# Tile-by-tile attention in a decoder kernel on eight cores, without filler matmuls from the attention on

## What was changed

Self attention is cut by tile. The row scores of tile 0 (both heads' pairs at once) come first, mixed with a few of tile 1; the row maxima go out in five groups (two of tile 0 with four pairs each, three of tile 1) in place of four. Turned scores and weighing are done first for tile 0 (`near_turned`, `near_weigh`, four groups), then for tile 1 (`turned_scores`, `weigh`, eight and four). Tile 0 then goes through its cross attention and its nine experts; the steps of tile 1 are put between them. The order of the experts is all of tile 0, then all of tile 1, with the hidden activations two ahead in place of three. Some PSUM banks, buffers and semaphores are regrouped, some copies move from ScalarE to VectorE, and all `keep_warm` calls from `scores` on are gone; those before stay. The core of the diff:

```diff
-STEPS = [(0, 0), (1, 0)] + [(e + 2 * (1 - u), u) for e in range(SLICES - 2) for u in (0, 1)] + [(SLICES - 2, 1), (SLICES - 1, 1)]
-LEAD = 3
+STEPS = [(e, u) for u in (0, 1) for e in range(SLICES)]
+LEAD = 2
+GROUPS = ((0, 0, 4), (0, 4, 4), (1, 0, 4), (1, 4, 2), (1, 6, 2))
 # ScalarE, after the exponents
+            context_weights(0)
+            exponents(NPAIR - 1)
+            context_rows(0)
             act.preload_act_table(ACT.Silu)
+            turned_x5(0)
...
             hidden(0)
             hidden(1)
+            gate_half(0)
             hidden(2)
             hidden(3)
             hidden(4)
+            act.preload_act_table(ACT.Exp)
+            context_weights(1)
+            act.preload_act_table(ACT.Silu)
+            hidden(5)
+            context_rows(1)
+            hidden(6)
+            turned_x5(1)
+            hidden(7)
+            hidden(8)
             gate_half(1)
-            for n in range(5, len(STEPS)):
+            for n in range(9, len(STEPS)):
                 hidden(n)
 # VectorE
+            live(0, POOL_QUADS)
+            row_maxima(18, 19)
+            values_of(0)
+            parts_of_maxima(3, lambda: row_maxima(20), nothing)
+            weighed(0)
+            row_maxima(21)
+            turned_weighed(0)
+            row_maxima(22)
+            self_stats(0)
+            row_maxima(23)
+            norm_apply(4, 0, (0,), residual, x4)
+            parts_of_maxima(4, nothing, nothing)
+            turned_x4(0)
+            context_scores(0)
+            live(1, 6)
             attended_rows(0)
+            live(1, 7)
+            dve.wait_ge(res_ps[4], 1)
+            norm_stats(5, (0,), residual)
+            values_of(1)
+            norm_apply(5, 0, (0,), residual, x5)
...
 # TensorE
+            def near_turned(g):
+                if g == 0:
+                    pe.wait_ge(v_sb, 1)
+                else:
+                    pe.wait_ge(exp_done[0], g)
+                pe.wait_ge(appended, 32 * (g // 2 + 1))
+                for t in range(2):
+                    for i in range(2):
+                        for par in range(2):
+                            lo = i * NEAR_WIDTH + t * P
+                            last = mmul(bank[4 + par][:, lo:lo + P - t * OWN], stack_k[at(par, 3), 2 * g + i, t * P:(t + 1) * P],
+                                        stack_q[at(par, 3), 2 * g + i, t * OWN:P], start=True, stop=True)
+                last.then_inc(st_ps[0], 1)
+            def near_weigh(g):
+                hg, s = divmod(g, 2)
...
+                for t in range(2):
+                    for j in range(4):
+                        last = mmul(bank[VALUES][32 * j:32 * j + 32, hg * P + t * OWN:(hg + 1) * P], vpad[:, t, 4 * g + j],
+                                    prob0[:, g % 2, j % 2, j // 2, t * P:t * P + P - t * OWN],
+                                    start=s == 0 and t == 0, stop=s == 1 and t == 1)
+                last.then_inc(pv_done[0], 1)
...
-            pe.wait_ge(mT_sb, 1)
-            keep_warm(2, 6)
             turned_scores(0)
-            keep_warm(1, 7)
...
-            keep_warm(5, 0)
+            pe.wait_ge(exp_done[0], 4)
+            turn_values(0)
+            scores(21)
+            maxima(3)
+            pe.wait_ge(kv_blk, 3)
+            turned_scores(1)
+            turn_weighed(0)
+            scores(22)
+            attended(0)
+            scores(23)
+            weigh(0)
+            turned_scores(2)
+            turned_scores(3)
+            turn_x4(0)
+            maxima(4)
+            score_context(0)
+            turned_scores(4)
+            weigh(1)
+            turned_scores(5)
+            pe.wait_ge(mT_sb, len(GROUPS))
+            turned_scores(6)
+            weigh(2)
             turn_weights(0)
+            turned_scores(7)
             weigh_context(0)
-            keep_warm(2, 0)
             turn_rows(0)
+            weigh(3)
             project_context(0)
+            turn_values(1)
             turn_x5(0)
+            turn_weighed(1)
             pe.wait_ge(experts_loaded, 16 * 3)
             pe.wait_ge(x5T_sb, 1)
             expand(0)
+            gate(0)
+            attended(1)
+            expand(1)
+            down(0)
+            expand(2)
+            turn_x4(1)
+            down(1)
+            expand(3)
+            score_context(1)
...
+            expand(8)
             turn_x5(1)
+            down(7)
+            pe.wait_ge(x5T_sb, 2)
             gate(1)
-            for n in range(LEAD, len(STEPS)):
+            for n in range(9, len(STEPS)):
                 expand(n)
-                down(n - LEAD + 1)
+                down(n - 1)
```

More of the change, by code:

```diff
@@ L443, in _, with live @@
             arrived(pool, "pack_sel")
[L444 to L452, removed]
+            def live(u, n):
+                pool.wait_ge(exp_done[u], n + 1)
+                bits = diagonals(u, n).bitcast(I32)
+                pool.tensor_tensor(bits, bits, live_as(live_bits.bitcast(I32), u), ALU.mult).then_inc(live_pool[u], 1)
+            for g in range(POOL_QUADS):
+                live(0, g)
+            live(1, 0)
+            live(1, 1)
+            rstd_of(4, 0, slice(0, 1))
+            for n in range(2, POOL_PAIRS):
+                live(1, n)
+            rstd_of(5, 0, slice(0, 1))
+            rstd_of(4, 1, slice(1, 2))
+            rstd_of(5, 1, slice(1, 2))
+            for u in range(NU):
+                rstd_of(6, u, slice(u, u + 1))
         @block.scalar
@@ L617, in _ @@
             stacked_k(4)
+            stacked_q(2)
+            stacked_k(5)
+            stacked_k(6)
+            stacked_q(3)
+            stacked_k(7)
+            maxima(0)
             act.wait_ge(v_ps, 1)
@@ L622, in _ @@
                     last = do(vpad[:, :, h:h + 4, HD * s:HD * s + HD],
-                              tiles(bank[6])[:, :, h * HD:(h + 4) * HD].rearrange("p t (h d) -> p t h d", d=HD), ACT.Copy)
+                              tiles(bank[4])[:, :, h * HD:(h + 4) * HD].rearrange("p t (h d) -> p t h d", d=HD), ACT.Copy)
             last.then_inc(v_sb, 1)
[L625 to L629, removed]
+            near_exponents(0)
@@ L630, in _ @@
+            near_exponents(1)
+            maxima(1)
+            near_exponents(2)
+            maxima(2)
+            near_exponents(3)
             exponents(0)
-            maxima(1)
-            stacked_q(3)
+            maxima(3)
             exponents(1)
-            maxima(2)
             exponents(2)
-            exponents(3)
-            maxima(3)
-            for n in range(4, NPAIR):
+            maxima(4)
+            for n in range(3, NPAIR - 1):
                 exponents(n)
-            act.wait_ge(attT_ps, 1)
@@ L641, in _ @@
[L641 to L660, removed]
+            def context_weights(u):
+                act.wait_ge(cs_sub, u + 1)
+                do(pc[u], pc[u], ACT.Exp).then_inc(cp_ready, 1)
@@ L661, in _, with context_rows @@
                 for half in range(2):
                     act.wait_ge(cpT_ps, 2 * u + half + 1)
-                    do(pT[:, 2 * half:2 * half + 2, u * P:(u + 1) * P], tiles(bank[6 * u + half][:, 0:2 * P]),
+                    do(pT[:, 2 * half:2 * half + 2, u * P:(u + 1) * P], tiles(bank[(FIRST, SECOND)[half][u]][:, 0:2 * P]),
                        ACT.Copy).then_inc(cpT_sb, 1)
+            def context_rows(u):
+                act.wait_ge(coT_ps, u + 1)
+                do(catt[:, u * P:(u + 1) * P], bank[SECOND[u]][:, 0:P], ACT.Copy).then_inc(co_ready, 1)
@@ L888, in _, with row_maxima @@
             V.tensor_copy(stack_q[:, 0], bank[1][:, 0:Q]).then_inc(q_sb, 1)
-            def row_maxima(g, first, end):
-                for k in range(first, end):
-                    n = 6 * g + k
+            def row_maxima(*which):
+                for n in which:
+                    u, p, s = SCORES[n]
                     dve.wait_ge(s_ps, n + 1)
@@ L907, in _, with parts_of_maxima @@
-            for g in range(QUADS):
-                following = g + 1 < QUADS
-                dve.wait_ge(s_max, 6 * g + 6)
-                chain(V.tensor_copy(sparts[:, g, :, :, 0], smax[:, g]))
-                V.tensor_tensor(srest[:, g], smax[:, g], sparts[:, g, :, :, 0], ALU.subtract).then_inc(link, 1)
+            def parts_of_maxima(k, between, later):
+                m = GROUPS[k][2]
+                pieces = sparts[:, k, 0:6 * m].rearrange("p (r s a) -> p r s a", r=2, a=m)
+                whole, remainder = smax[:, k, :, 0:m], srest[:, k, :, 0:m]
+                dve.wait_ge(s_max, SCORED[k])
+                chain(V.tensor_copy(pieces[:, :, 0], whole))
+                V.tensor_tensor(remainder, whole, pieces[:, :, 0], ALU.subtract).then_inc(link, 1)
@@ L912, in _ @@
                 steps[0] += 1
-                if following:
-                    row_maxima(g + 1, 0, 1)
-                dve.wait_ge(link, steps[0])
-                V.tensor_copy(sparts[:, g, :, :, 1], srest[:, g]).then_inc(link, 1)
+                mark = steps[0]
```

(170 more changed lines are left out.)

436 lines of the change are left out of this document (167 added, 269 removed).

## The program it belongs to

```python
x = _layernorm(x + mamba(x))                       # layer 0: selective scan
x = _layernorm(x + compressed_memory(ctx_1024, x)) # layer 0: strided convolution over memory
x = _layernorm(x + ternary_ffn(x))                 # layer 0: quantized weights and activations
x = _layernorm(x + self_attention(x))              # layer 1: 16 heads of 8, causal
x = _layernorm(x + cross_attention(x, ctx, mask))  # layer 1: 32 context tokens
x = _layernorm(x + moe(x))                         # layer 1: shared expert + top 2 of 8

# moe, per token: every expert is computed, then weighed with its gate (0 for those not chosen)
shared = silu(x @ shared_w1.T) @ shared_w2.T
gates = zeros(T, 8); gates[top2] = softmax(top2 logits)
out = shared + sum_e gates[:, e] * (silu(x @ experts_w1[e]) @ experts_w2[e].T)
```

## Baseline

| what | value |
|---|---|
| times, 3 runs | median 161.28 us (158.96 to 161.63) |
| profiled execution | 160.26 us, span 158.4 us on the slowest core (155.4 to 158.4) |
| busy share of the span | TensorE 88%, weight loads 59%, VectorE 56%, ScalarE 48%, GpSimd 22% |
| granted TensorE clock | 1.00 in every stretch read from 0 to 158 us on that core; 0.993 to 1.000 over the cores |
| first row maximum | 74.0 us |
| first expert matmul | 120.35 us |
| last matmul ends | 153.67 us |

### Its profile

One profiled execution on the slowest core, in us unless ns is written; L12 is line 12 of the kernel. 1 busy time (PEld: TensorE's weight loads), 2 busy tenths in 40 slices (PEclk: granted clock), 3 DMA queues, 4 the chain that ended last, 5 costly groups with the idle time before them and its releaser, 6 DMA issues.

```text
span 158.4 us, 3093 instructions; the slowest of 8 cores (155.4 to 158.4 us)
## 1 busy us (share of the span) xinstructions
PE 138.9 (88%) x1160; PEld 93.2 (59%) x1172; DVE 88.4 (56%) x305; ACT 75.9 (48%) x163; POOL 34.5 (22%) x53
## 2 busy tenths in 40 slices
PE   0399899999898899789999999998998999999970
PEld 0236446667573355464334355753566999999970
DVE  0055249965559997735997882535954652111251
ACT  3038875649601555365666588621372533333310
POOL 8100058015462000307402445002010000000011
PEclk9999999999999999999999999999999999999999
DMA  5299900029999900000000000000000000000000
GB/s 118 52 252 273 361 17 6 0 70 305 280 293 326 422 16 0 0 4 0 0 3 0 6 2 6 0 0 4 0 0 0 2 4 0 0 4 2 0 11 24
DMA packets 2873, 11.34 MB, mean 72 GB/s; under 512 B 473, under 2 KB 1321, under 8 KB 2346
## 3 DMA queue, kind: packets, MB, share of 16 engines
q1 hardware_dynamic: 2570, 10.88, 21.6%
q10 hardware_dynamic: 288, 0.26, 0.7%
HBM read 10.98 MB, written 0.13 MB: 70 GB/s over the span
## 4 chain that ended last, share of the span: by engine, by line
PE 57%; DVE 16%; DMA 10%; issue 6%; ACT 5%; POOL 2%; SPq 1%; POOLq 0%; DVEq 0%; ACTq 0%
PE bank L1545 10%; PE bank L1557 8%; DMA s_pack_ffn<-in_pack_ffn 6%; PE bank L1327 4%; DMA xT<-in_xT 3%; PE bank L1049 3%; PE bank L1293 3%; PE bank L1367 2%; PE bank L1388 2%; PE bank L1123 2%; PE bank L1305 2%; DVE hid_mem L853 2%; DVE x L716 2%; DVE stats L705 2%; PE bank L1125 2%
## 5 line engine op out<-in xcount | busy, mean ns | idle before, releaser
L405 POOL TENSOR_TENSOR rstd<-var,minus_half 128x2 f32<-128x2 f32 (+1 forms) x12 | 7.5, 624 | 73.4 <-DVE var L710 73.4
L457 ACT ACTIVATE level_mem<-bank 128x512 f32<-128x512 f32 (+2 forms) x30 | 12.7, 435 | 21.0 <-PE bank L1545 18.7
L1049 PE MATMUL bank<-warm 128*128 128x512 bf16 x77 | 20.3, 380 | 0.5 <-issue 0.3
L1545 PE MATMUL bank<-x5T,experts 128*128 128x128 f32 x144 | 19.1, 277 | 0.5 <-ACT x5T L457 0.5
L1557 PE MATMUL bank<-experts,level_mem 128*128 128x128 f32 x144 | 18.7, 275 | 0.0
L1545 PEld LDWEIGHTS bank<-x5T,experts 128*128 128x128 f32 x144 | 17.4, 192 | 0.6 <-issue 0.6
L900 DVE CUSTOM_DVE_ANT_0 level_mem<-bank,s_pack_sel 128x512 bf16<-128x512 f32 (+1 forms) x32 | 16.4, 553 | 2.4 <-PE bank L1327 2.3
L1557 PEld LDWEIGHTS bank<-experts,level_mem 128*128 128x128 f32 x144 | 17.4, 192 | 0.0
L1005 DVE SCALAR_TENSOR_TENSOR hq_mem<-bank,gates,hq_mem 128x128 f32<-128x128 f32 x16 | 5.6, 351 | 17.8 <-PE bank L1557 17.8
L1049 PEld LDWEIGHTS bank<-warm 128*128 128x128 bf16 x87 | 7.9, 98 | 8.2 <-issue 1.1
L1056 PE MATMUL bank<-xT,w_in 128*128 128x512 f32 x8 | 6.5, 989 | 6.5 <-DMA w_in<-in_w_in 6.5
(11 more groups left out here) (249 smaller groups left out, 267.9 us busy)
## 6 DMA issues: line engine op xcount, KB each, us to landing
experts<-in_w SPq DMA_DIRECT2D x3, 1536.0 KB, 18.5
s_pack_sel<-in_pack_sel SPq DMA_DIRECT2D x1, 1712.0 KB, 10.6
s_pack_ffn<-in_pack_ffn SPq DMA_DIRECT2D x1, 768.0 KB, 9.3
s_pack_cross<-in_pack_cross SPq DMA_DIRECT2D x1, 748.0 KB, 11.2
s_pack_lev<-in_pack_lev SPq DMA_DIRECT2D x1, 576.0 KB, 5.6
s_pack_mem<-in_pack_mem SPq DMA_DIRECT2D x1, 576.0 KB, 12.0
s_pack_out<-in_pack_out SPq DMA_DIRECT2D x1, 384.0 KB, 9.8
s_pack_bc<-in_pack_bc SPq DMA_DIRECT2D x1, 320.0 KB, 4.4
```

The lines of the kernel that those rows point to most:

```text
L405: pool.tensor_tensor(rstd[:, k - 1, tt], var[:, k - 1, tt], minus_half[:, tt], ALU.pow).then_inc(rstd_ready[k - 1], 1)
L457: return nc.scalar.activation(out_, in_, func, **kw)
L1049: mmul(bank[free][:], warm[:, 0:P], warm[:], start=True, stop=True)
L1545: last = mmul(dst[:, c * P:(c + 1) * P], experts[:, e, c * P:(c + 1) * P], x5T[:, u * P:(u + 1) * P], start=True, stop=True)
```

## A guess before measuring

Bounds: VectorE's row maxima fed by TensorE, then cross attention's serial chain; the experts are TensorE alone. First expert 9 us earlier, less 4 us of tile 1's cross attention and 1 us of stalls, nets 4 to 5: 156.5 us, range 151 to 161.5.

## On the chip

Change in run time: +16.0%.

The changed kernel takes 185.57 us (median of 4 runs, 184.78 to 186.45) against 160.12 us (158.93 to 161.63, 4 runs): 1.160 times the time before, 95% interval 1.143 to 1.177. It is slower by 25 us. The profiled execution took 185.05 us, 183.1 us on its slowest core (core 4), 176.2 on its fastest.

The account below looks back on a forecast made before the run.

Parts of the forecast that it names:

- The expert stage was to grow by 5 us: Expert stage: carries tile 1's cross attention on TensorE, about 4 us, plus about 1 us of stalls.
- 1 us of stalls: Expert stage: about 1 us of stalls at ScalarE's two extra table loads.
- The step that failed: Expert stage: tile 1's cross attention chain laid beside tile 0's experts, adding only about 4 us on TensorE and 1 us stalls.
- The first expert was to come 9 us earlier: Path to tile 0's first expert: first expert matmul near 111 us, against 120.35 us before.
- the clock, which the sum took as full: TensorE's granted clock, 1.00 throughout so far; the sum of 4 to 5 us subtracts nothing for a fall.
- The second term: Self attention on VectorE: row maxima from 74 us, about 19 us, plus about 4 us interleaved; last maximum ends near 97.
- 4 were forecast: VectorE among the row maxima: tile 0's copies, statistics and splits of the maxima, interleaved, add about 4 us.
- The third term: After the last maximum: tile 0's x4, cross attention and x5 take about 14 of the 15.0 us; first expert near 111.
- The way to the other side: Attention without fillers: clock halves while TensorE waits, 10 us lost, time 166 us; slower by over 2% had chance 0.12.
- the forecast gain of 4 to 5 us: Whole kernel: first expert 9 us earlier, less 4 us of tile 1's cross attention and 1 us of stalls.
- no filler is left from the row scores on: TensorE after 78 us: the 29 fillers there, 8.6 us of its time, go.
- The larger number of narrower matmuls: Self attention on TensorE: turned scores 64 to 96 matmuls, up to 2.9 us more; weighing 64 to 96, perhaps 1 to 2.

## Afterwards

### Why the prediction was wrong

The forecast was 156.5 us; it is 185.57 us, outside the range of 151 to 161.5, and slower where a gain was forecast. The main cause is that the new order hides little of what it lays side by side, because the steps of both tiles stand in the same queues and an engine that waits at one step holds up the other tile's next one. With fillers that held TensorE's clock up to the experts, about 16 of the 25 us remained (176.1 against 160.4 us, fillers' own time included), and 12.1 us arose in the expert stage of a typical core, where that kernel has no fillers. The lost clock comes on top.

**The expert stage was to grow by 5 us: it grew by 13.8.** This is the largest part of the loss. The forecast counted tile 1's matmuls (4 us) and 1 us of stalls. From the first to the last expansion it took 30.3 us before and 44.1 us after on a typical core, and 42.4 us with fillers that held the clock at 1.00 into the experts. So 12.1 us have nothing to do with the clock; in the changed kernel it was at half for another 3 us or so in the first experts. The matmuls were sized about right (some 4 us, an estimate from their start times). The stalls were not: TensorE's recorded waits come to 6.2 us in place of 1, and some 2 us more are not told apart. With tile 1's cross attention taken out from between the experts the stretch fell to 30.6 us, while the first expert came 15.3 us later and the total stayed (177.5 against 176.1 us). The step that failed took the chain of tile 1 as hidden behind dense experts. Of the recorded waits, 2.3 us are for tile 1's x4 and x5 (the results of its two layer norms), which VectorE does behind tile 0's adds and gate choice. The other 3.9 us are for tile 0's own Silus and one of its adds, which stand behind tile 1's steps on ScalarE and VectorE. Swapping two places in VectorE's queue alone removed waits of 1.3 and 1.6 us and took the time from 176.1 (one run) to 173.5 us. Whether a longer lead of the hidden activations (two ahead now, three before) would have covered the waits was not tested.

**The first expert was to come 9 us earlier: it came 8.4 us later on the typical core (126.6 against 118.2 us).** This is the largest part of the miss. Three terms failed. The first is the clock, which the sum took as full. It fell at about 86 us on the slowest core, after TensorE had stood idle from 84 to 86 us for the DMA of the first maxima. It stayed at half to about 120 us on most cores and into the experts on two. With dense fillers up to the experts the first expert came at 121.8 us in place of 126.6, and the time fell by 9.4 us to 176.1.

The second term is the last row maximum, forecast near 97 us where the kernel before had 93.4, so 3.6 us later. On the typical core it ended 15.1 us later (106.3 against 91.2 us), and still 12.8 us later with the clock held (104.0 us). The row maxima themselves were sized right (19.5 us with their reads). The steps put between them were sized too low: up to the last maximum VectorE was busy for 23.9 us on the slowest core, 6.2 us more than before, where 4 were forecast. What was missed altogether is that VectorE waits for scores, 9.0 us in the changed kernel and 2.4 before, since the scores are queued on TensorE behind its waits for the split maxima (4.0 us), for the DMA (2.3 us) and for the exponents and masks (0.9 us). The splitting in turn stands on VectorE behind row maxima that wait for scores: on the slowest core the second group's began at 85.3 us and ended at 90.4, two stretched operations included, of which more below. In a trace with the clock held VectorE waits just as long, 9.2 us, but there the fillers stand ahead of the scores too. No run moved the scores alone, so this reading rests on the traces.

The third term is the chain from the last maximum to the first expert, forecast at 14 us. It took 20.3 us on the typical core, and 17.8 us with the clock held, its fillers included. How early the first expert could come at full clock without the fillers' own time stays open; with 59 fillers in place of 141 the clock was lost, and the run could not tell. The earliest that any trace of the new order shows is 119.9 us, on one core of the run with fillers in the first gap alone, where the clock was back from 106 us; the kernel before has 117.4 to 120.3 us.

**The way to the other side was named, and its size was near, but it was weighted too low and was not the whole of it.** A half clock was put at 10 us and 166 us, within a chance of 0.12 for slower. Fillers up to the experts gave back 9.4 us, their own time taken off. Leaving the fillers from the row scores on out of the old order, where nothing else changes, costs about 6 us (166.4 against 160.4): by itself more than the forecast gain of 4 to 5 us. And the clock is not all: with it held throughout, the new order took 181.6 us, of which the fillers between the experts are about 5.5.

**What held:** no filler is left from the row scores on, and the expert matmuls at full clock still take 0.89 us a group. The larger number of narrower matmuls, for which up to 2.9 us and 1 to 2 us were named, added nothing at full clock: with the clock held the turned scores took 4.4 us and the weighing 6.0 us on the typical core, against 5.7 and 6.0 us before.

### What to carry to other kernels

Work laid beside other work is hidden only as far as every engine that it passes through reaches it in its own queue without a wait. Before its time is subtracted, follow the second chain step by step through each queue, with the lead that the first chain has there. Here nine dense steps of one tile hid some 3.5 us at most of the other tile's small steps, which put the first expert back by 15.3 us when they ran ahead of the experts. And before fillers are taken out, look for the waits they covered, and price the stretch after each of them at the half clock.

### What the runs showed of the hardware

In the changed kernel the clock did not come back at once with a mostly busy engine. On the slowest core TensorE was busy 8.9 of 10 us from 100 to 110 us and 8.5 of 10 us from 110 to 120 us at a granted clock of 0.50 throughout, and the clock rose only near 134 us, after windows with 2.00 of 2.00 us busy. On core 0 the windows from 104 to 108 us also read 2.00 of 2.00 us, and there it stayed at 0.50 until near 120 us. The granted clocks of 0.50 and 1.00 are the two levels of 1.2 and 2.4 GHz. The Trainium skill (TensorE: Matmul & The Clock Gate, Part 1) says that the low level is the default and that activity releases it. This trace agrees on the two levels, with 0.50 and 1.00 in its windows and 2.01 and 0.89 us for a group of eight expert matmuls; that the low level is the default it does not show, as its first windows read 1.00.

A cast of 8 elements per partition took 1.22 us. VectorE's lines in the changed kernel (start us, us):

```profile
87.86 1.22 DVE L938 CAST sparts<-srest 128x8 bf16<-128x8 f32 x1
89.00 0.68 DVE L922 CUSTOM_DVE_ANT_0 level_mem<-bank,s_pack_sel 128x512 bf16<-128x512 f32 x1
...
89.61 0.81 DVE L943 TENSOR_TENSOR sparts<-srest,sparts 128x8 bf16<-128x8 f32 x1
```

and GpSimd's at the same time:

```profile
87.79 2.61 POOL L451 TENSOR_TENSOR hid_mem<-hid_mem,s_pack_sel 128x512 int32<-128x512 int32 x2 [11.37 <-ACT hid_mem L469]
```

The same lines take 0.17 and 0.16 us elsewhere. Here both run while GpSimd is busy with two operations, and the second ends as these end (90.4 us), while a row maximum with its scores in PSUM runs in its usual 0.68 us between them. With a third such case, 1.25 us at 95.38 us beside a GpSimd operation from 95.35 to 96.61 us, this adds 2.8 us to VectorE's queue on the slowest core, in the stretch that bounds tile 0. The Trainium skill (SBUF — State Buffer, "Who interferes with whom") says that VectorE's casts and its operations with two inputs in SBUF can meet a GpSimd operation on a shared pair of ports, where the second to start waits until the first is done. These rows agree.
